# Four-block network on one Trainium2 core: the experts' down product in fp16 pairs, with the gate table and the expert-weight loads moved

## The chip, the cores and the metric

The kernel runs on one core of one Trainium2 chip. The metric is the device time of one execution in microseconds (us); lower is better. Engines: PE (TensorE) multiplies, ACT (ScalarE) and DVE (VectorE) do elementwise work and may read PSUM, POOL (GpSimd) does elementwise work in SBUF and issues indirect DMAs, SP (SyncE) issues plain DMAs.

## The reference

The input is 1024 tokens of 256 columns. Four residual blocks follow each other, each fed with the layer norm of what the one before left: a state-space scan with a gate, a mixture of experts, a cross attention of 32 heads, and a feed-forward with block-quantised weights and activations. Only the second is changed:

```python
# 8 experts, each token goes to its top 2; I = 704, H = 256
for e in range(E):
    h = jax.nn.silu(xf @ w1[e].T) * (xf @ w3[e].T)
    out = out + combine[:, e:e + 1] * (h @ w2[e].T)
```

`combine` holds two weights per token, out of a softmax by an integer table of exponentials.

## The kernel before, in words

After the first block's layer norm, PE forms the router's logits, DVE ranks the tokens, and the token list of each expert is laid out in tiles of 128 rows: `SLOT_TILES` = 23 tiles, each belonging to one expert (`tile_expert`). The normed rows lie in DRAM as an fp16 high and an fp16 low half (`normed_rows`).

**The rounds.** `expert_round(r)` (L842) is the hand-written order of PE, r from 0 to 24. In one round PE does: `turn_h(r-2)` (L821, six fp32 transposes of the gated hidden rows into PSUM), `turn_rows(r)` (L796, four fp16 transposes of the gathered rows, waits for the gather's semaphore `row_in`), `up(r-1)` (L804, 24 fp16 products of 352 columns, waits for `w_placed`, the split weights of its expert), and `down(r-2)` (L830, six fp32 products of 256 columns: hidden rows times `w2`, which stays in fp32). PE's `expert_of` (L793) reads the tile's expert into a register.

**The other engines in a round.** ACT runs `copy_ht` (L1245, two copies of 384 columns from PSUM to SBUF), `copy_rows` (L1234) and `silus` (L1239). DVE runs `gate_h` (L1690, silu times the second product, which waits for the end of `up`), `quants` (L1703, only in rounds 13 to 16 and 18 to 21: one step of the quantisation of each feed-forward weight) and `copy_down` (L1698, 256 columns from PSUM, divided by `WSCALE` = 256, into `yrow`, which SP stores at L450). The tiles `silu_h`, `hbuf` and `ht` are in two buffers each.

**POOL in that stage** has a list of its own (L516 to L553). It gathers rows 0 to 2; gather 3 waits for `gates_done`, because its rows overwrite the exponential table that DVE needs for the gate weights (`lut`, L1676 to L1688). Then come 20 chunks of the up weights of experts 3 to 7, `split_piece` (L497): CAST (L499), subtraction (L501) and COPY (L503), 704 columns each. Behind each of the first nine chunks one more gather is issued (rows 4 to 12). Gathers 13 and 14 come behind the last chunk (L524); then eight tiles of a rotary embedding (L537 to L548), with one gather (rows 15 to 22) behind each. `HELD` = 12 row buffers are held at first, then three are used in turn.

**Order at the start.** DVE's gate table (L1677 on) waits at L1674 for `row_in[0]`, the landing of gather 0. SP loads `w2` for experts 0 to 5 at L434 and L437, waits for gather 0 (L438) and loads experts 6 and 7. `down(0)` waits for all eight loads.

Of the kernel before, what the change touches and what calls it, by code (L numbers as in the profile page):

```python
# [13 lines left out]
P = 128  # L14
B, L, H = 4, 256, 256
# [6 lines left out]
E, I = 8, 704  # L22
IC = I // 2
KI = (I + P - 1) // P
SLOT_TILES = (2 * T + E * (P - 1)) // P
# [46 lines left out]
def need(eng, sem, value):  # L72

    if not isinstance(value, int) or value > 0:
        eng.wait_ge(sem, value)
# [59 lines left out]
def build(nc, x, ctx_t, mix, dt_proj, route, w13, w2, late, ffn_w1, ffn_w2, con, con16, bc_select, ident_b, out,  # L135
# [4 lines left out]
    with ExitStack() as ctx:  # L140
# [3 lines left out]
        def sem(name):  # L144
            return ctx.enter_context(nc.semaphore(name))
# [54 lines left out]
        def col(table, tensor, name, a=0, b=None):  # L200
# [42 lines left out]
        ln_stats, ln_mv, ln_sd, ln_out, ln_chain = map(sem, ("ln_stats", "ln_mv", "ln_sd", "ln_out", "ln_chain"))  # L243
        dve_step, act_step = sem("dve_step"), sem("act_step")
        zero_pad, proj_mm, proj_copied, conv_done, u_done = map(
# [17 lines left out]
            sem, ("stack_zero", "v_copied", "roped", "cast_hi", "stacked", "q_mm", "rope_tab", "sin_done"))  # L263
        k_mm, v_mm, k_saved, v_saved, k_roped, rope_step, sin_signed, stack_ones = map(
            sem, ("k_mm", "v_mm", "k_saved", "v_saved", "k_roped", "rope_step", "sin_signed", "stack_ones"))
        q_raw, pq_step, stacked_late, vst_zero = map(sem, ("q_raw", "pq_step", "stacked_late", "vst_zero"))
        y_saved, skip_ready, pad_zero = sem("y_saved"), sem("skip_ready"), sem("pad_zero")
        gelu_read, f2_last = sem("gelu_read"), sem("f2_last")
        sp_exped, sp_squared = sem("sp_exped"), sem("sp_squared")
        bout_added, bias_step, bias_split, f_rounded, fy_done, f2_rounded = map(  # L270
            sem, ("bout_added", "bias_step", "bias_split", "f_rounded", "fy_done", "f2_rounded"))
        t1_mm, t1_copied, mx_mm, mx_done, s_mm, exp_done, v_unit = map(
# [3 lines left out]
            sem, ("pv_mm", "o_copied", "ot_mm", "o_norm", "at_mm", "at_copied", "wo_mm", "attn_done"))  # L276
        o_rec, fq_chain, f2_chain, hq_ready = map(
            sem, ("o_rec", "fq_chain", "f2_chain", "hq_ready"))
        hq_mm, hq_copied, f1_mm, gelu_done, fq_done, ft_mm, ft_copied, f2_mm, f2_done = map(
# [124 lines left out]
        def _(sp):  # L404
# [10 lines left out]
            if upto >= 2:  # L415
# [227 lines left out]
        def _(pe):  # L643
# [146 lines left out]
            pe.wait_ge(experts_known, 1)  # L790
            pe.wait_ge(pad_zero, 2)
# [29 lines left out]
            def turn_h(i, b):  # L821
                pe.wait_ge(h_done, i + 1)
                need(pe, ht_copied, 2 * i)
                for j in range(KI):
                    last = nc.tensor.transpose(ps[:, 4 + j // 3, (j % 3) * P:(j % 3 + 1) * P],  # L825
                                               hbuf[b][:, j * P:(j + 1) * P], ident)
                    if j % 3 == 2:
                        last.then_inc(ht_mm, 1)

            def down(i, b):  # L830
                e = expert_of(i)
                if isinstance(i, int) and i == 0:
                    pe.wait_ge(in_w2, 16 * E)
                pe.wait_ge(ht_copied, 2 * i + 2)
                need(pe, down_copied, i)
                for j in range(KI):
                    last = mm(ps[:, 7, 0:H], ht[b][:, j, :],  # L837
                              w2s[:, bass.ds(e, 1), j, :].rearrange("p a n -> p (a n)"),
                              start=(j == 0), stop=(j == KI - 1))
                last.then_inc(down_mm, 1)  # L840
# [271 lines left out]
        def _(act):  # L1112
# [126 lines left out]
            def silus(i, b):  # L1239
                act.wait_ge(up_mm, 2 * i + 1)  # L1240
                need(act, h_done, i - 1)
                A(silu_h[b].rearrange("p (h n) -> p h n", h=2), ps[:, 0:2, 0:IC], ACT.Silu,  # L1242
                  scale=1.0 / WSCALE).then_inc(silu_done, 1)

            def copy_ht(i, b):  # L1245
                act.wait_ge(ht_mm, 2 * i + 1)
                need(act, down_mm, i - 1)
                A(ht[b][:, 0:3, :], ps[:, 4, 0:3 * P], ACT.Copy).then_inc(ht_copied, 1)  # L1248
                act.wait_ge(ht_mm, 2 * i + 2)
                A(ht[b][:, 3:6, :], ps[:, 5, 0:3 * P], ACT.Copy).then_inc(ht_copied, 1)  # L1250

            skewed(act, SLOT_TILES, [(2, copy_ht), (0, copy_rows), (1, silus)])
            if upto < 3:
# [137 lines left out]
        def _(dve):  # L1391
# [272 lines left out]

            for b in range(2):
                v.memset(hbuf[b][:, I:KI * P], 0.0).then_inc(pad_zero, 1)
            tx = texp.rearrange("p (i e) -> p i e", e=E)
# [5 lines left out]
            dve.wait_ge(experts_known, 1)  # L1673
            dve.wait_ge(row_in[0], 16)  # L1674

# [6 lines left out]
            link(v.reciprocal(rec_, den))  # L1682
            link(v.tensor_scalar(gate_w[:, 0, :], rec_, 65536.0, None, ALU.mult))
            link(v.tensor_tensor(gate_w[:, 1, :], rec_, ev, ALU.mult))
            dve.wait_ge(sin_done, 1)
# [4 lines left out]
            def gate_h(i, b):  # L1690
                dve.wait_ge(up_mm, 2 * i + 2)
                dve.wait_ge(silu_done, i + 1)
                need(dve, ht_mm, 2 * i - 2)
                v.tensor_tensor(hbuf[b][:, 0:I].rearrange("p (h n) -> p h n", h=2),  # L1694
                                silu_h[b].rearrange("p (h n) -> p h n", h=2), ps[:, 2:4, 0:IC], ALU.mult) \
# [240 lines left out]
```

## Time and profile before

| what | value |
|---|---|
| median of three runs | 614.96 us (610.62 to 615.08) |
| the profiled execution | 610.07 us, its span 608.2 us |
| busy in the span | PE 474.5, DVE 406.5, ACT 341.2, POOL 281.3 us |
| `up` matmuls, L815 | 91.8 us in 552 |
| `down` matmuls, L837 | 63.4 us in 276 |
| POOL's subtraction of a chunk, L501 | 30.5 us in 20 |

The rows below come from one execution. Times are us from the start of the span; a row of the timeline has start, duration, engine, line, operation, shapes and count, and in brackets the idle time before it with what ended it. A row of the chain of waits has start, length and what ran there; that chain is followed back from the last instruction. A row of one line's instructions has minimum/median/maximum in ns.

### The profile page before, as it was taken

Reading aid. Unit: us, or ns where it says so; the run is one execution under the profiler, and the core shown is the slowest. Engines: PE = TensorE matmul, PEld = TensorE weight load, DVE = VectorE, ACT = ScalarE, POOL = GpSimd, SP = SyncE. Lnnn points to the kernel's source line nnn. Section 1 sums busy time; section 2 is a strip of 40 time slices with the busy share of each in tenths; the row PEclk is TensorE's granted clock in tenths of the full one; section 3 lists DMA queues with packets and bytes.
Section 4 is the critical chain, followed back from the end, with each engine's and each line's share of the span. In section 5 each row is a group of like instructions: output and inputs, shape, how many; then the busy total and the mean of one; then the engine's idle time right before and its main releaser. Section 6 shows DMA issues by size and latency. Waiting matters only on the chain.

```text
span 608.2 us, 9624 instructions
## 1 busy us (share of the span) xinstructions
PE 474.5 (78%) x3176; PEld 276.6 (45%) x3176; DVE 406.5 (67%) x588; ACT 341.2 (56%) x496; POOL 281.3 (46%) x274
## 2 busy tenths in 40 slices
PE   3443988788786699999999999087888888985455
PEld 1111333232254377777777777063334333752234
DVE  2879999999987311111443533756888885499996
ACT  1495788788857222322222334936999997116372
POOL 0001788888801499999864001758611112700043
PEclk9565999999996899999999999569999999997597
DMA  8900000000069411102213103400000000000001
GB/s 313 396 4 1 0 2 0 0 1 1 0 249 393 163 51 46 36 18 87 62 36 105 27 24 103 136 23 2 2 2 1 0 0 3 1 1 0 1 26 44
DMA packets 12229, 35.87 MB, mean 59 GB/s; under 512 B 1720, under 2 KB 8000, under 8 KB 10656
## 3 DMA queue, kind: packets, MB, share of 16 engines
q1 hardware_dynamic: 10320, 30.25, 13.3%
q0 software_dynamic: 1872, 5.11, 3.0%
q8 instruction: 25, 0.41, 0.3%
q14 instruction: 12, 0.10, 0.1%
HBM read 30.24 MB, written 5.11 MB: 58 GB/s over the span
## 4 chain that ended last, share of the span: by engine, by line
PE 45%; DVE 14%; ACT 6%; issue 4%; POOL 2%; DMA 2%; ACTq 0%; DVEq 0%; POOLq 0%
PE ps L815 15%; PE ps L837 10%; PE ps L925 4%; ACT work L1320 4%; PE ps L915 3%; PE ps L825 2%; POOL weights L557 2%; PE ps L910 1%; DVE weights L1765 1%; DVE stats L1405 1%; PE ps L1008 1%; DVE weights L1567 1%; PE ps L876 1%; PE ps L935 1%; PE ps L800 1%
## 5 line engine op out<-in xcount | busy, mean ns | idle before, releaser
L482 POOL TENSOR_TENSOR weights<-weights,work 128x1024 f32<-128x1024 f32 x31 | 73.1, 2358 | 74.2 <-DVE weights L1502 73.0
L815 PE MATMUL ps<-weights,work 128*128 x552 | 91.8, 322 | 0.1
L1765 DVE TENSOR_REDUCE weights<-ps 128x1024 f32 (+1 forms) x64 | 78.1, 1226 | 16.0 <-PE ps L910 16.0
L1694 DVE TENSOR_TENSOR work<-work,ps 128x704 f32<-128x704 f32 x23 | 20.4, 888 | 91.0 <-PE ps L815 88.2
L698 PE MATMUL ps<-weights,constants 128*128 128x512 f32 x128 | 62.7, 613 | 17.3 <-POOL weights L482 17.3
L1502 DVE TENSOR_TENSOR_SCAN weights<-weights,ps 128x1024 f32<-128x1024 f32 x32 | 73.2, 2287 | 2.8 <-ACT weights L1162 0.2
L1320 ACT ACTIVATE work<-ps 128x512 f32<-128x512 f32 x128 | 70.1, 601 | 7.9 <-PE ps L915 7.4
L815 PEld LDWEIGHTS ps<-weights,work 128*128 128x128 f16 x552 | 52.8, 97 | 32.9 <-issue 1.4
L837 PE MATMUL ps<-weights,work 128*128 x276 | 63.4, 379 | 0.7 <-ACT work L1250 0.7
L1248 ACT ACTIVATE work<-ps 128x384 f32<-128x384 f32 x23 | 11.3, 491 | 90.9 <-PE ps L825 90.9
L837 PEld LDWEIGHTS ps<-weights,work 128*128 128x128 f32 x276 | 51.5, 189 | 8.3 <-issue 1.0
L915 PE MATMUL ps<-work 32*128 32x256 f16 x256 | 35.7, 276 | 13.9 <-ACT work L1320 12.2
L600 POOL COPY work<-weights 128x256 f32 (+1 forms) x32 | 12.7, 399 | 70.7 <-PE ps L925 70.2
L698 PEld LDWEIGHTS ps<-weights,constants 128*128 128x128 f32 x128 | 22.2, 189 | 47.8 <-POOL weights L482 30.2
L1170 ACT ACTIVATE work<-ps 128x1024 f32<-128x1024 f32 x31 | 31.6, 1020 | 18.8 <-POOL weights L482 12.1
L1162 ACT ACTIVATE weights<-weights 128x1024 f32<-128x1024 f32 x32 | 36.4, 1137 | 5.5 <-DVE weights L1491 5.5
L1496 DVE TENSOR_TENSOR ps<-weights,ps 128x1024 f32<-128x1024 f32 x32 | 38.7, 1209 | 1.1 <-PE ps L676 1.0
L635 POOL TENSOR_TENSOR weights<-weights 128x256 bf16<-128x256 bf16 x6 | 7.4, 1235 | 62.7 <-ACT weights L1382 62.7
L557 POOL DMA_INDIRECT weights<-expert_rows,slots x16 | 15.4, 960 | 44.5 <-DMA expert_rows<-work 39.9
L925 PE MATMUL ps<-work 128*32 128x256 f32 x512 | 34.8, 390 | 0.0
L1242 ACT ACTIVATE work<-ps 128x704 f32<-128x704 f32 x23 | 17.4, 757 | 24.7 <-PE ps L815 24.7
L501 POOL TENSOR_TENSOR weights<-weights,mix_params 128x704 f16<-128x704 f32 x20 | 30.5, 1526 | 1.6
(266 smaller groups left out, 966.2 us busy)
## 6 DMA issues: line engine op xcount, KB each, us to landing
weights<-in_w SPq DMA_DIRECT2D x8, 1408.0 KB, 13.8
weights<-in_w SPq DMA_DIRECT2D x8, 768.0 KB, 9.4
expert_rows<-work SPq DMA_DIRECT2D x23, 128.0 KB, 1.7
work<-in_ffn_w SPq DMA_DIRECT2D x2, 1024.0 KB, 5.2
weights<-in_late SPq DMA_DIRECT2D x1, 1536.0 KB, 7.2
resid<-in_x SPq DMA_DIRECT2D x1, 1024.0 KB, 8.6
weights<-in_bc_select SPq DMA_DIRECT2D x1, 1024.0 KB, 10.7
normed_rows<-work SPq DMA_DIRECT2D x2, 512.0 KB, 7.5
```

The costliest lines, as they stand in the source:

```text
L482: nc.gpsimd.tensor_tensor(state[k % 4], state[k % 4], crow[k % 2], ALU.mult).then_inc(prod_done, 1)
L698: last = mm(ps[:, 6 + h, :], ident, state[k % 4][:, h * 512:(h + 1) * 512], start=False, stop=(n == NST - 1))
L815: last = mm(ps[:, 2 * m + h, 0:IC], xgt[b][:, (2 * px + k) * P:(2 * px + k + 1) * P], w13h[:, bass.ds(e, 1), m, k, h * IC:(h + 1) * IC, pw ...
L837: last = mm(ps[:, 7, 0:H], ht[b][:, j, :], w2s[:, bass.ds(e, 1), j, :].rearrange("p a n -> p (a n)"), start=(j == 0), stop=(j == KI - 1))
L915: return mm(ps[:, 4 + j % 2, t * L:(t + 1) * L], qkt[b][r, (2 + t) * P:(3 + t) * P], qkt[(b + 3) % TURN][r, 4 * P:6 * P], start=(t == 0), ...
L925: last = mm(ps[j * HS:(j + 1) * HS, 7, 0:L], vu[b % 2][:, t, j * HS:(j + 1) * HS], pexp[b % 2][:, (j * 2 + t) * L:(j * 2 + t + 1) * L], st ...
L1162: A(decay[k % 4], dts[:, d, :], ACT.Exp, scale=acoef[:, n + d * NST:n + d * NST + 1]) \
L1170: A(crow[k % 2], ps[:, 4:6, :], ACT.Copy).then_inc(c_copied, 1)
L1320: A(pexp[b % 2][:, 2 * j * L:2 * (j + 1) * L], ps[:, 4 + j % 2, :], ACT.Exp, scale=float(1.0 / np.sqrt(HD))).then_inc(exp_done, 1)
L1496: v.tensor_tensor(u_b, dtu[:, k // NST, :], u_b, ALU.mult).then_inc(drive_done, 1)
L1502: v.tensor_tensor_scan(state[k % 4], decay[k % 4], driven(k).rearrange("p a n -> p (a n)"), 0.0, ALU.mult, ALU.add).then_inc(scan_done, 1)
L1765: v.tensor_reduce(rows[:, 2 * half:2 * half + 2, :, 24], ps[:, 2 * half:2 * half + 2, :].rearrange("p j (t k) -> p j t k", t=2), AX.X, ALU ...
```

## The change

- `down` multiplies in fp16. The hidden rows and `w2` are each split into a high and a low fp16 part. Six products of 512 columns take the high rows times [high, low] weights side by side; six of 256 columns take the low rows times the high weights.
- The split of `w2` is done anew for each row tile. ACT writes the high part (`round_w2`, two instructions of 768 columns, first in its round), DVE the low part (`rest_of_w2`, two `scalar_tensor_tensor` of 768 columns, first in its round; both inputs in SBUF). Both engines now read the tile's expert into a register. The target `w2_parts` is one buffer: `round_w2(i)` waits for `down(i-1)`.
- `copy_ht` writes the high rows in fp16; DVE adds `rest_of_ht` (two of 384 columns, one input in PSUM). `copy_down` becomes a reduction over 512 columns of PSUM.
- `silu_h`, `hbuf` and `ht` have one buffer each. The waits on `h_done`, `ht_mm`, `down_mm` move up by one tile.
- DVE's gate table no longer waits for gather 0. `round_w2` waits for `gates_done` before its first tile.
- SP holds back `w2` of experts 4 to 7 until gather 0 has landed, where it held back 6 and 7.
- The `w2` wait of `down(0)` moves to ACT and DVE. The gate weights absorb the factor 1/`WSCALE`. Unused semaphores go.

```diff
-        silu_h = [c(I) for _ in range(2)]
-        hbuf = [c(KI * P) for _ in range(2)]
+        silu_h = c(I)
+        hbuf = c(KI * P)
+        ht_high, ht_low = (c(KI * P, F16).rearrange("p (j s) -> p j s", j=KI) for _ in range(2))
...
-        ht = [c(KI * P).rearrange("p (j s) -> p j s", j=KI) for _ in range(2)]
+        w2_parts = c(KI * 2 * H, F16).rearrange("p (j a n) -> p j a n", j=KI, a=2)
+        w2_high, w2_low = w2_parts[:, :, 0, :], w2_parts[:, :, 1, :]
...
-                for e in range(1, E - 2):
+                for e in range(1, E - 4):
                     load_w2(e)
                 sp.wait_ge(row_in[0], 16)
-                for e in range(E - 2, E):
+                for e in range(E - 4, E):
                     load_w2(e)
...
             def turn_h(i, b):
                 pe.wait_ge(h_done, i + 1)
-                need(pe, ht_copied, 2 * i)
+                need(pe, ht_rest, 2 * i)
...
             def down(i, b):
-                e = expert_of(i)
-                if isinstance(i, int) and i == 0:
-                    pe.wait_ge(in_w2, 16 * E)
                 pe.wait_ge(ht_copied, 2 * i + 2)
+                pe.wait_ge(w2_rest, 2 * i + 2)
                 need(pe, down_copied, i)
                 for j in range(KI):
-                    last = mm(ps[:, 7, 0:H], ht[b][:, j, :],
-                              w2s[:, bass.ds(e, 1), j, :].rearrange("p a n -> p (a n)"),
-                              start=(j == 0), stop=(j == KI - 1))
+                    mm(ps[:, 7, :], ht_high[:, j, :], w2_parts[:, j].rearrange("p a n -> p (a n)"), start=(j == 0),
+                       stop=False, skip_group_check=True)
+                pe.wait_ge(ht_rest, 2 * i + 2)
+                for j in range(KI):
+                    last = mm(ps[:, 7, 0:H], ht_low[:, j, :], w2_high[:, j, :], start=False, stop=(j == KI - 1),
+                              skip_group_check=True)
                 last.then_inc(down_mm, 1)
...
+            def round_w2(i, b):
+                if isinstance(i, int) and i == 0:
+                    act.wait_ge(in_w2, 16 * E)
+                    act.wait_ge(gates_done, 1)
+                    act.wait_ge(experts_known, 1)
+                e = act.value_load(tile_expert[0:1, bass.ds(i, 1)], min_val=0, max_val=E - 1)
+                need(act, down_mm, i)
+                for h in range(2):
+                    A(w2_high[:, 3 * h:3 * h + 3, :],
+                      w2s[:, bass.ds(e, 1), 3 * h:3 * h + 3, :].rearrange("p a j n -> p (a j) n"), ACT.Copy,
+                      scale=WSCALE).then_inc(w2_rounded, 1)
-            skewed(act, SLOT_TILES, [(2, copy_ht), (0, copy_rows), (1, silus)])
+            skewed(act, SLOT_TILES, [(2, round_w2), (2, copy_ht), (0, copy_rows), (1, silus)])
...
             dve.wait_ge(experts_known, 1)
-            dve.wait_ge(row_in[0], 16)
...
+            def rest_of_w2(i, b):
+                if isinstance(i, int) and i == 0:
+                    dve.wait_ge(in_w2, 16 * E)
+                e = dve.value_load(tile_expert[0:1, bass.ds(i, 1)], min_val=0, max_val=E - 1)
+                need(dve, down_mm, i)
+                for h in range(2):
+                    dve.wait_ge(w2_rounded, 2 * i + (h + 1))
+                    v.scalar_tensor_tensor(out=w2_low[:, 3 * h:3 * h + 3, :],
+                                           in0=w2s[:, bass.ds(e, 1), 3 * h:3 * h + 3, :]
+                                           .rearrange("p a j n -> p (a j) n"), scalar=WSCALE,
+                                           in1=w2_high[:, 3 * h:3 * h + 3, :], op0=ALU.mult, op1=ALU.subtract) \
+                        .then_inc(w2_rest, 1)
+            def rest_of_ht(i, b):
+                for h in range(2):
+                    dve.wait_ge(ht_copied, 2 * i + (h + 1))
+                    v.scalar_tensor_tensor(out=ht_low[:, 3 * h:3 * h + 3, :],
+                                           in0=ps[:, 4 + h, 0:3 * P].rearrange("p (j s) -> p j s", j=3),
+                                           scalar=1.0 / WSCALE, in1=ht_high[:, 3 * h:3 * h + 3, :], op0=ALU.mult,
+                                           op1=ALU.subtract).then_inc(ht_rest, 1)
             def copy_down(i, b):
...
-                v.tensor_scalar(yrow[b], ps[:, 7, 0:H], 1.0 / WSCALE, None, ALU.mult).then_inc(down_copied, 1)
+                v.tensor_reduce(yrow[b], ps[:, 7, :].rearrange("p (a n) -> p n a", a=2), AX.X, ALU.add) \
+                    .then_inc(down_copied, 1)
-            skewed(dve, SLOT_TILES, [(1, gate_h), (1, quants), (2, copy_down)], peel=SLOT_TILES)
+            skewed(dve, SLOT_TILES, [(2, rest_of_w2), (2, rest_of_ht), (1, gate_h), (1, quants), (2, copy_down)], peel=SLOT_TILES)
```

## Rows read from the trace of the kernel before

**Rows 1.** Chain of waits, one round (r = 11): start, length, what.
```profile
276.79 0.66 PE ps L825 x6
277.45 0.22 PE ps L800 x4
277.67 3.73 PE ps L815 x24
281.40 2.59 PE ps L837 x12
```

**Rows 2.** Busy by stretch: PE, PEld, DVE, ACT, POOL, then clock, DMA.
```profile
238.00:258.00 20.00, 20.00 (x130) 15.36 (x129) 3.94 (x6) 5.61 (x12) 18.31 (x19) 1.00 0.14 41
```

**Rows 3.** Chain of waits, later stage: eight bf16 products of 256 columns.
```profile
601.32 0.88 PE ps L1102 x8
```

**Rows 4.** Instructions of three lines, ns min/median/max.
```profile
L1183 ACT ACTIVATE work<-weights x12: 782/782/792, 66.0 to 153.7; 128x704 f16<-128x704 f32 x12
L1484 DVE SCALAR_TENSOR_TENSOR weights<-weights x6: 1218/1224/1226, 37.9 to 47.9; 128x1024 f32<-128x1024 f32 x6
L1694 DVE TENSOR_TENSOR work<-work,ps x23: 886/889/889, 209.1 to 367.8; 128x704 f32<-128x704 f32 x23
```

**Rows 5.** Timeline of POOL from gather 3 to gather 13.
```profile
206.58 0.94 POOL L511 DMA_INDIRECT constants<-normed_rows,token_of_slot  x1 [7.14 <-DVE work L1688]
...
240.38 0.78 POOL L499 CAST mix_params<-weights 128x704 f16<-128x704 f32 x1
241.24 1.53 POOL L501 TENSOR_TENSOR weights<-weights,mix_params 128x704 f16<-128x704 f32 x1
242.83 0.98 POOL L503 COPY weights<-mix_params 128x704 f16<-128x704 f16 x1
244.08 0.99 POOL L511 DMA_INDIRECT work<-normed_rows,token_of_slot  x1 [0.27 <-POOL weights L503]
...
249.77 0.78 POOL L499 CAST mix_params<-weights 128x704 f16<-128x704 f32 x1
...
288.34 0.99 POOL L511 DMA_INDIRECT rope_scratch<-normed_rows,token_of_slot  x1 [0.27 <-POOL weights L503]
```

**Rows 6.** Timeline of PE: the transposes of row tile 13.
```profile
291.67 0.39 PE L800 MATMUL ps<-constants,rope_scratch 128*128 128x128 f16 x4
```

**Rows 7.** DVE and POOL against each other: timeline rows, and line L545.
```profile
L545 POOL TENSOR_TENSOR constants<-normed,signed_sin x8: 515/518/2657, 292.0 to 331.5; 128x128 f32<-128x128 f32 x8
...
304.07 2.28 DVE L1596 TENSOR_TENSOR work<-work,dt_proj 128x2048 f32<-128x2048 f32 x1
...
577.35 0.69 DVE L1851 TENSOR_SCALAR weights<-weights 128x2048 bf16<-128x2048 bf16 x1
...
585.76 1.70 POOL L635 TENSOR_TENSOR weights<-weights 128x256 bf16<-128x256 bf16 x1 [1.89 <-ACT weights L1382]
...
586.98 1.04 DVE L1851 TENSOR_SCALAR weights<-weights 128x2048 bf16<-128x2048 bf16 x1
```

**Rows 8.** Timeline of DVE: the gate table's first instruction.
```profile
201.31 1.23 DVE L1677 TENSOR_TENSOR work<-constants,work 128x1032 f32<-128x1032 f32 x1 [5.45 <-DMA work<-normed_rows,token_of_slot]
```

**Rows 9.** Timeline of PE: `up(1)`, after an idle stretch.
```profile
211.16 5.50 PE L815 MATMUL ps<-weights,work 128*128 x24
```

**Rows 10.** Timeline of DVE: first quantisation step of both weights, with `copy_down` behind.
```profile
296.87 2.28 DVE L1567 TENSOR_REDUCE dt_proj<-work 128x64 f32<-128x2048 f32 x1
...
301.47 0.42 DVE L1701 TENSOR_SCALAR work<-ps 128x256 f32<-128x256 f32 x1
...
332.84 2.28 DVE L1567 TENSOR_REDUCE dt_proj<-work 128x64 f32<-128x2048 f32 x1
...
336.07 0.42 DVE L1701 TENSOR_SCALAR work<-ps 128x256 f32<-128x256 f32 x1
```

**Rows 11.** Chain of waits: the last two `down` products.
```profile
367.74 2.59 PE ps L837 x12
...
371.72 2.87 PE ps L837 x12
```

More of the change, by code:

```diff
@@ L276, in build @@
             sem, ("pv_mm", "o_copied", "ot_mm", "o_norm", "at_mm", "at_copied", "wo_mm", "attn_done"))
-        o_rec, fq_chain, f2_chain, hq_ready = map(
-            sem, ("o_rec", "fq_chain", "f2_chain", "hq_ready"))
+        o_rec, f2_chain, hq_ready = map(
+            sem, ("o_rec", "f2_chain", "hq_ready"))
         hq_mm, hq_copied, f1_mm, gelu_done, fq_done, ft_mm, ft_copied, f2_mm, f2_done = map(
@@ L790, in _ @@
             pe.wait_ge(experts_known, 1)
-            pe.wait_ge(pad_zero, 2)
+            pe.wait_ge(pad_zero, 1)
             def expert_of(i):
@@ L822, in turn_h @@
                 pe.wait_ge(h_done, i + 1)
-                need(pe, ht_copied, 2 * i)
+                need(pe, ht_rest, 2 * i)
                 for j in range(KI):
                     last = nc.tensor.transpose(ps[:, 4 + j // 3, (j % 3) * P:(j % 3 + 1) * P],
-                                               hbuf[b][:, j * P:(j + 1) * P], ident)
+                                               hbuf[:, j * P:(j + 1) * P], ident)
                     if j % 3 == 2:
@@ L1240, in silus @@
                 act.wait_ge(up_mm, 2 * i + 1)
-                need(act, h_done, i - 1)
-                A(silu_h[b].rearrange("p (h n) -> p h n", h=2), ps[:, 0:2, 0:IC], ACT.Silu,
+                need(act, h_done, i)
+                A(silu_h.rearrange("p (h n) -> p h n", h=2), ps[:, 0:2, 0:IC], ACT.Silu,
                   scale=1.0 / WSCALE).then_inc(silu_done, 1)
@@ L1246, in copy_ht @@
                 act.wait_ge(ht_mm, 2 * i + 1)
-                need(act, down_mm, i - 1)
-                A(ht[b][:, 0:3, :], ps[:, 4, 0:3 * P], ACT.Copy).then_inc(ht_copied, 1)
+                need(act, down_mm, i)
+                A(ht_high[:, 0:3, :], ps[:, 4, 0:3 * P], ACT.Copy, scale=1.0 / WSCALE).then_inc(ht_copied, 1)
                 act.wait_ge(ht_mm, 2 * i + 2)
-                A(ht[b][:, 3:6, :], ps[:, 5, 0:3 * P], ACT.Copy).then_inc(ht_copied, 1)
-            skewed(act, SLOT_TILES, [(2, copy_ht), (0, copy_rows), (1, silus)])
+                A(ht_high[:, 3:6, :], ps[:, 5, 0:3 * P], ACT.Copy, scale=1.0 / WSCALE).then_inc(ht_copied, 1)
+            def round_w2(i, b):
[4 more added lines that the diff above has]
+                e = act.value_load(tile_expert[0:1, bass.ds(i, 1)], min_val=0, max_val=E - 1)
+                need(act, down_mm, i)
+                for h in range(2):
[3 more added lines that the diff above has]
+            skewed(act, SLOT_TILES, [(2, round_w2), (2, copy_ht), (0, copy_rows), (1, silus)])
             if upto < 3:
@@ L1663, in _ @@
             v.tensor_copy(token_of[:], ps[:, 7, 0:SLOT_TILES]).then_inc(tokens_known, 1)
-            for b in range(2):
-                v.memset(hbuf[b][:, I:KI * P], 0.0).then_inc(pad_zero, 1)
+            v.memset(hbuf[:, I:KI * P], 0.0).then_inc(pad_zero, 1)
             tx = texp.rearrange("p (i e) -> p i e", e=E)
@@ L1682, in _ @@
             link(v.reciprocal(rec_, den))
-            link(v.tensor_scalar(gate_w[:, 0, :], rec_, 65536.0, None, ALU.mult))
-            link(v.tensor_tensor(gate_w[:, 1, :], rec_, ev, ALU.mult))
+            link(v.tensor_scalar(gate_w[:, 0, :], rec_, 65536.0 / WSCALE, None, ALU.mult))
+            link(v.scalar_tensor_tensor(out=gate_w[:, 1, :], in0=rec_, scalar=1.0 / WSCALE, in1=ev, op0=ALU.mult,
+                                        op1=ALU.mult))
             dve.wait_ge(sin_done, 1)
@@ L1692, in gate_h @@
                 dve.wait_ge(silu_done, i + 1)
-                need(dve, ht_mm, 2 * i - 2)
-                v.tensor_tensor(hbuf[b][:, 0:I].rearrange("p (h n) -> p h n", h=2),
-                                silu_h[b].rearrange("p (h n) -> p h n", h=2), ps[:, 2:4, 0:IC], ALU.mult) \
+                need(dve, ht_mm, 2 * i)
+                v.tensor_tensor(hbuf[:, 0:I].rearrange("p (h n) -> p h n", h=2),
+                                silu_h.rearrange("p (h n) -> p h n", h=2), ps[:, 2:4, 0:IC], ALU.mult) \
                     .then_inc(h_done, 1)
+            def rest_of_w2(i, b):
[17 more added lines that the diff above has]
+                                           op1=ALU.subtract).then_inc(ht_rest, 1)
             def copy_down(i, b):
```

12 lines of the change are left out of this document (7 added, 5 removed).

## The prediction

> **What bounds the kernel now.** I read the chain of waits first. In the expert stage it is PE alone, round after round [rows 1]: `turn_h` 0.66, `turn_rows` 0.22, `up` 3.73, `down` 2.59, in all 7.20 us, and nothing between. The table by stretch says the same: PE 20.00 us busy of 20.00 at the full clock (1.00, which is 2.4 GHz), with DVE at 3.94 and ACT at 5.61 [rows 2]. So time taken from PE counts, and DVE and ACT have room. The same row holds the warning: POOL is busy 18.31 of 20.
>
> So I read POOL's timeline next [rows 5]. From gather 3 at 206.58 to gather 13 at 288.34 it works without a pause: 81.8 us for twenty chunks. With a gather behind it a chunk takes 4.70 us (240.38 to 245.08), without one (288.34 - 249.77) / 11 = 3.5 us. Gather 13 stands behind the last chunk, and PE begins to transpose its rows at 291.67 [rows 6], 3.3 us after the issue, just when PE's own work gets there. In this kernel POOL and PE reach tile 13 together. Whatever shortens PE's rounds before tile 13 is worth nothing unless POOL gets there sooner too.
>
> **The change on PE.** Eight bf16 products of 256 columns take 0.88 us, 0.110 each, weight loads included [rows 3]. 512 columns I price as two of these, 0.22. The new `down` is 6 x 0.22 + 6 x 0.110 = 1.98 us against 2.59: 0.61 saved per tile, 14.0 us over 23 tiles if nothing else moved. The round becomes 6.59 us.
>
> **What it adds on ACT and DVE.** From 704 columns in 0.889 and 1024 in 1.224 [rows 4], DVE costs 1.05 ns per further column: 0.96 us for each 768-column half of `rest_of_w2`, 0.55 for each half of `rest_of_ht`, 0.69 for the new `copy_down`. ACT's halves of 768 are 0.782 x 768/704 = 0.85. Count from the end of `down(i-1)`, which frees the one weight buffer. ACT has rounded both halves at 1.7 and turned the hidden rows by 2.7. DVE has its `copy_down` at 0.7, the low weights at 0.9 + 2 x 0.96 = 2.8, the low hidden rows at 3.9. PE comes to `down(i)` at 0.66 + 0.22 + 3.73 = 4.61. So the new chain is hidden with 1.8 us to spare. `gate_h` runs from 4.61 to 5.5, and PE's next `turn_h` is at 6.59, so the single `hbuf` and `silu_h` cost nothing either. The register loads on ACT and DVE stand where both wait for `down` anyway; uncovered, they come out of the 1.8. Behind ACT's new wait stand `copy_ht`, `copy_rows` and `silus`; the last is due first, and it has until the end of `up`.
>
> **What it does to POOL.** This is the step that decides. Two rows show how DVE and POOL stand to each other [rows 7]. A POOL subtraction that takes 0.52 us took 2.66 when a DVE instruction with two SBUF inputs (2.28 us) began with it: it was held for 2.14, all but 0.14 of the DVE time. And the other way: DVE's L1851 took 1.04 in place of 0.69, beginning at 586.98 while a POOL instruction ran until 587.46. Each waits until the other's instruction is over. In the rounds before, no DVE instruction has two SBUF inputs (`gate_h` and `copy_down` read PSUM), so POOL runs free. The new `rest_of_w2` reads `w2` and `w2_high`, both in SBUF, twice a tile. Each one holds POOL for 0.96 - 0.14 = 0.82 us.
>
> Twelve tiles (0 to 11) are rounded before gather 13 can be issued: 24 holds, at most 19.7 us. A hold that falls into a gather's issue (1.27 us of each 4.70) costs less; going through the phases of a chunk, I get 0.9 us per tile while gathers stand between (6.4 tiles, 5.8 us) and two full holds less the gaps, 1.5, afterwards (5.6 tiles, 8.4 us). Sum 14.2 us. The rows show only a subtraction held. If CAST and COPY are not, only the 1.53 us of L501 can be hit, and I put the holds at 3 us in all; if nothing in a chunk is held, 0. I take 14.2, since the nearest row shows a POOL instruction that reads SBUF held whole, and CAST and COPY read SBUF too.
>
> The Trainium skill speaks to this: GPSIMD Engine Reference, section 2 (Architecture), says that GpSimd's cores have one read and one write port into SBUF, both shared with the Vector engine, and section 1 (Specifications) that they contend with Vector instructions that have two SBUF inputs. By that rule one-input CAST and COPY would be held as well; the trace has no overlap that shows it. By the rows alone, read narrowly, the kernel would come out at rival A's time; by the rule, at the forecast's.
>
> **What moves.** The gate table no longer waits the 5.45 us for gather 0 [rows 8], so gather 3 and POOL's list start 5.45 us sooner (POOL sat idle 7.14 before it [rows 5]). If the table holds up the issue of gathers 0 to 2 that runs beside it, about 1 us of this is lost; that is in the range. The four `w2` loads held back leave the queue freer for gather 0, so PE may start earlier, but PE then only waits longer at tile 13: nothing. Four loads instead of two now follow gather 0, and `round_w2(0)`, with ACT's round behind it, waits for the last; that too falls before tile 13. The up weights stay far from due: the reference's routing gives the experts 4, 3, 2, 2, 2, 2, 2, 2 tiles, so expert 3, whose chunks are done near 226, is first used by `up(9)`, near 270.
>
> **The sum**, against the profiled execution (610.07):
> - Gather 13: -5.45 + 14.2 = 8.8 us later. PE, eleven `down` ahead (6.7 us), comes to tile 13 at about 285 and waits until 300.4.
> - After 15 us of idling the next `up` is slow. `up(1)` took 5.50 after an idle stretch [rows 9] against 3.73: +1.7 (0 to 3.7).
> - Twelve `down` (tiles 11 to 22) after the wait: -12 x 0.61 = -7.3.
> - Quantisation rounds: the first step keeps DVE from 296.87 to 301.47, 4.60 us, and 3.23 for the second weight [rows 10]. `gate_h` ends at 5.5, the step at 10.1, `copy_down` at 10.8, the low weights at 12.7, where PE wants them at 6.59 + 4.61 = 11.2: 1.5 late, and 0.2 for the second weight. The 2.28 us steps fit bare (10.4), but not behind a late round or a POOL wait. Bare about 2, at most 5; I take 3.5.
> - The last `down` has no `up` to hide behind. Before, it began 371.72 - 370.33 = 1.39 after `down(21)` [rows 11]; now 2.8. With the longer `copy_down`: +1.7.
>
> Sum: 8.8 + 1.7 - 7.3 + 3.5 + 1.7 = +8.4, so 618.5 us on that execution. It lies 4.9 us (0.8%) under the median of 614.96; on the median the sum is 623.4. Two of the three runs stand near 615, so I take 622.
>
> **The rivals.**
> A. POOL keeps nearly its pace (CAST and COPY are not held). Gather 13 comes at -5.45 + 3 = -2.45, the rest as above: -2.45 + 1.7 - 7.3 + 3.5 + 1.7 = -2.9, or 612. For it: no row shows a one-input POOL instruction held. Against it: they use SBUF like the others.
> B. The other side, clearly faster: POOL is not held in a chunk at all, and the quantisation steps and the clock cost nothing. Gather 13 then sets -5.45, and -5.45 - 7.3 + 1.7 = -11.1, or 604. It decides from a loss on POOL under 5.45 us. Against it: a held instruction of 2.66 us [rows 7].
> C. DVE becomes the bound of the rounds after tile 13: its two halves wait for POOL's rotary instructions and for the register load, and the low weights come later than 4.61. With 0.7 us in each of ten rounds, 8.4 + 7 = +15, or 630. For it: DVE's L1851 waited 0.35; against: 1.8 us of room.
>
> **How the numbers follow.** Forecast 0.57 (own range 616 to 628: holds of 9 to 19.7 us, quantisation 2 to 5), A 0.23, B 0.07, C 0.13. The range 607 to 631 leaves out B, the lower part of A and the upper half of C. One per cent (about what a measurement of this kernel can tell) is 6.1 us: slower begins at 621.1, faster below 608.8. Slower: C and three fifths of the forecast, 0.47. Faster: B and two fifths of A, 0.17. Within: the rest, 0.36.
>
> **What would show it.** Right: L501's successor and its neighbours lengthened by up to 0.8 us wherever `rest_of_w2` runs; PE idle some 15 us before the transposes of tile 13, released by a gather's DMA; `down` near 2.0 us a tile; rounds of 6.6 us after that except for the first quantisation steps; POOL's gather 3 near 201. Wrong: chunk instructions of unchanged length, no PE idling at tile 13, or gaps before `down` in every round.

## The result, and the profile after

The changed kernel takes 622.73 us (median of four runs, 622.47 to 622.85), the kernel before in the same comparison 613.49 us (610.62 to 615.08). The ratio is 1.0144, with a 95% interval of 1.0101 to 1.0188; by the medians the change costs 9.2 us. The profiled execution took 622.84 us with a span of 621.0, against 610.07 and 608.2 before.

First the chain of waits of the changed kernel: gather 13 and what follows it, the first round with a quantisation step, a plain round, and the last two `down` (start, length, what ran; L819 is `up`, L840 and L844 the two halves of `down`, L829 `turn_h`, L804 `turn_rows`).

```profile
295.57 0.96 POOL weights L507
...
296.81 2.78 DMA rope_scratch<-normed_rows,token_of_slot
299.59 0.05 issue
299.63 0.61 PE ps L804 x4
300.24 0.35 issue
300.60 6.15 PE ps L819 x24
306.75 1.29 PE ps L840 x6
308.04 0.66 PE ps L844 x6
...
313.30 0.90 issue
314.20 1.46 PE ps L840 x6
...
358.30 3.74 PE ps L819 x24
362.04 1.29 PE ps L840 x6
363.33 0.66 PE ps L844 x6
363.99 0.66 PE ps L829 x6
364.64 0.22 PE ps L804 x4
...
376.21 0.67 PE ps L844 x6
...
378.95 0.96 DVE work L1724
...
380.00 2.24 PE ps L840 x6
382.24 1.29 PE ps L844 x6
```

A plain round ([rows 1] before) is now 3.74 + 1.29 + 0.66 + 0.66 + 0.22 = 6.57 us in place of 7.20: `down` takes 1.95 instead of 2.59. That part of the change does what it says. But in the rounds before tile 13 the chain no longer runs over PE. It runs over POOL's chunks (the 0.96 us COPY at 295.57 is the last of them) into gather 13, then over its DMA to PE. And at the end stands a `down` that waits for DVE's `rest_of_w2` (L1724).

Next the timeline of the changed kernel, POOL with one DVE row, and PE's transposes of tile 13 (start, length, engine, line, operation, shapes; in brackets the idle time before and what ended it).

```profile
201.76 0.94 POOL L515 DMA_INDIRECT constants<-normed_rows,token_of_slot  x1 [0.86 <-DVE work L1706]
...
216.38 1.35 POOL L515 DMA_INDIRECT work<-normed_rows,token_of_slot  x1 [0.27 <-POOL weights L507]
...
221.84 2.96 DVE L1724 SCALAR_TENSOR_TENSOR work<-weights,work 128x768 f16<-128x768 f16 x2 [0.49 <-ACT work L1267]
...
222.42 1.56 POOL L503 CAST mix_params<-weights 128x704 f16<-128x704 f32 x1
224.06 2.13 POOL L505 TENSOR_TENSOR weights<-weights,mix_params 128x704 f16<-128x704 f32 x1
...
237.63 1.58 POOL L507 COPY weights<-mix_params 128x704 f16<-128x704 f16 x1
...
296.81 0.99 POOL L515 DMA_INDIRECT rope_scratch<-normed_rows,token_of_slot  x1 [0.27 <-POOL weights L507]
...
299.63 0.61 PE L804 MATMUL ps<-constants,rope_scratch 128*128 128x128 f16 x4 [10.73 <-DMA rope_scratch<-normed_rows,token_of_slot]
```

POOL's list from gather 3 to gather 13 is 296.81 - 201.76 = 95.05 us; before it was 81.76 [rows 5]. It starts 4.82 us sooner and ends 8.47 us later. PE has been idle for 10.73 us when the rows of tile 13 land, and begins them 7.96 us later than before [rows 6]. All three chunk instructions are seen lengthened beside `rest_of_w2`: a CAST of 1.56 in place of 0.78, a subtraction of 2.13 in place of 1.53, a COPY of 1.58 in place of 0.98.

The same by line, over the whole stage: minimum/median/maximum in ns.

```profile
L503 POOL CAST mix_params<-weights x20: 775/777/1559, 202.7 to 292.6; 128x704 f16<-128x704 f32 x20
L505 POOL TENSOR_TENSOR weights<-weights,mix_params x20: 1517/1532/2134, 203.6 to 294.0; 128x704 f16<-128x704 f32 x20
L507 POOL COPY weights<-mix_params x20: 964/984/1586, 205.2 to 295.6; 128x704 f16<-128x704 f16 x20
L1724 DVE SCALAR_TENSOR_TENSOR work<-weights,work x46: 946/1282/2279, 214.0 to 378.9; 128x768 f16<-128x768 f16 x46
```

Medians hide it: a chunk instruction has its old length unless it is hit, so the maxima are the ones to read. DVE pays too: its own instruction needs 0.95 us; over the stage its median is 1.28, and 1.65 over the 24 ahead of gather 13.

Last the busy times by stretch of the changed kernel (start:end, its length, then busy time and count of PE, PEld, DVE, ACT, POOL, then granted clock, DMA share, GB/s).

```profile
238.00:258.00 20.00, 19.66 (x138) 12.86 (x136) 16.42 (x19) 10.41 (x18) 18.52 (x16) 1.00 0.14 41
...
300.60:306.75 6.15, 6.15 (x25) 3.30 (x26) 0.00 (x0) 1.12 (x2) 5.27 (x8) 0.61 0.09 25
...
380.00:383.50 3.50, 3.50 (x13) 1.86 (x14) 0.83 (x2) 0.00 (x0) 0.00 (x0) 0.57 0.02 5
...
413.50:443.50 30.00, 25.01 (x212) 13.72 (x215) 17.30 (x22) 18.46 (x33) 18.52 (x36) 0.81 0.00 1
```

Against [rows 2], DVE went from 3.94 to 16.42 busy and ACT from 5.61 to 10.41 in the same 20 us, while POOL, as busy as before, got through 16 instructions in place of 19. The next two lines show PE after an idle stretch: the `up` after the 10.73 us wait runs at a granted clock of 0.61, where 1.00 is 2.4 GHz and 0.50 is 1.2, and takes 6.15 in place of 3.73; the last `down`, after its wait of 2.48 us for DVE, runs at 0.57. The last line belongs to a later stage and is taken up below.

### The profile page after: what moved, and what is told of

It is laid out like the page before. It is cut to its first block, busy times and chain, and to the rows that moved or that the text cites. A ratio compares the mean times of both kernels' runs of the same rounds, so it can differ in the third digit from the quotient of the medians.

```text
span 621.0 us, 9827 instructions
## 1 busy us (share of the span) xinstructions
PE 469.8 (76%) x3176; PEld 254.1 (41%) x3176; DVE 492.1 (79%) x679; ACT 372.8 (60%) x543; POOL 298.6 (48%) x274
## 4 chain that ended last, share of the span: by engine, by line
PE 30%; POOL 17%; DVE 15%; ACT 5%; issue 5%; DMA 2%; DVEq 0%; ACTq 0%; POOLq 0%
PE ps L819 7%; POOL weights L505 6%; PE ps L931 4%; POOL weights L507 4%; ACT work L1339 4%; POOL mix_params L503 3%; PE ps L921 3%; PE ps L840 3%; POOL weights L561 2%; DVE weights L1807 2%; POOL work L515 2%; PE ps L916 1%; PE ps L844 1%; DVE stats L1424 1%; PE ps L1108 1%
## 5 line engine op out<-in xcount | busy, mean ns | idle before, releaser
L819 PE MATMUL ps<-weights,work 128*128 x552 | 91.7, 322 | 0.8 <-ACT work L1243 0.5
L1267 ACT ACTIVATE work<-weights 128x768 f16 x46 | 36.3, 836 | 81.5 <-PE ps L844 74.7
L1724 DVE SCALAR_TENSOR_TENSOR work<-weights,work 128x768 f16<-128x768 f16 x46 | 60.8, 1361 | 14.4 <-ACT work L1267 13.5
L819 PEld LDWEIGHTS ps<-weights,work 128*128 128x128 f16 x552 | 53.3, 97 | 32.7 <-issue 1.7
L604 POOL COPY work<-weights 128x256 f32 (+1 forms) x32 | 12.8, 401 | 71.3 <-PE ps L931 70.8
L921 PE MATMUL ps<-work 32*128 32x256 f16 x256 | 36.1, 281 | 13.9 <-ACT work L1339 12.3
L840 PE MATMUL ps<-work 128*128 128x512 f16 x138 | 35.5, 395 | 10.6 <-DVE work L1724 7.3
L505 POOL TENSOR_TENSOR weights<-weights,mix_params 128x704 f16<-128x704 f32 x20 | 34.7, 1735 | 1.6
L515 POOL DMA_INDIRECT work<-normed_rows,token_of_slot x13 | 14.5, 1116 | 36.5 <-DVE token_of_slot L1682 29.1
```

Source lines behind the costliest of these rows:

```text
L505: nc.gpsimd.tensor_tensor(chunks_h[:, i, :, 1], chunks[:, i, :], rounded_late, ALU.subtract) .then_inc(w_lo, 1)
L819: last = mm(ps[:, 2 * m + h, 0:IC], xgt[b][:, (2 * px + k) * P:(2 * px + k + 1) * P], w13h[:, bass.ds(e, 1), m, k, h * IC:(h + 1) * IC, pw ...
L840: mm(ps[:, 7, :], ht_high[:, j, :], w2_parts[:, j].rearrange("p a n -> p (a n)"), start=(j == 0), stop=False, skip_group_check=True)
L921: return mm(ps[:, 4 + j % 2, t * L:(t + 1) * L], qkt[b][r, (2 + t) * P:(3 + t) * P], qkt[(b + 3) % TURN][r, 4 * P:6 * P], start=(t == 0), ...
L1724: v.scalar_tensor_tensor(out=w2_low[:, 3 * h:3 * h + 3, :], in0=w2s[:, bass.ds(e, 1), 3 * h:3 * h + 3, :] .rearrange("p a j n -> p (a j) n ...
```

## The experiments

Theory: `rest_of_w2` reads two SBUF operands, and while it runs POOL's chunk instructions stand, so that gather 13 and tile 13 come late. Rivals: the two engines don't hold each other up and the loss lies in PE's new waits; or the moved loads or the gate table cost it.

**The holds taken away, all else kept.** The second input of `rest_of_w2` comes from PSUM instead of SBUF; the kernel then leaves out the subtraction of the high weights.

```diff
-                                           in1=w2_high[:, 3 * h:3 * h + 3, :], op0=ALU.mult, op1=ALU.subtract) \
-                        .then_inc(w2_rest, 1)
+                                           in1=ps[:, 7, 0:H].unsqueeze(1).broadcast_to([P, 3, H]), op0=ALU.mult,
+                                           op1=ALU.subtract).then_inc(w2_rest, 1)
```

> The changed kernel, with one edit: rest_of_w2 subtracts 256 columns of PSUM bank 7 in place of w2_high, so that its DVE instructions have one input in SBUF and one in PSUM. Number, size and order of the instructions stay; left out is the subtraction of the high weights. Theory (the two SBUF inputs hold POOL): the chunk instructions on POOL are back at 0.78, 1.53 and 0.98 us in every chunk, gather 13 is issued near 283.5 (296.8 in the changed kernel), PE's wait of 10.7 us before the transposes of tile 13 is gone and with it the slow up behind it (2.4 us), and the kernel takes 609 to 611 us (622.7 before the edit). Rival (the loss comes from single buffers and the longer chain on ACT and DVE, and POOL is late for another reason): the time stays within 2 us of 622.7.

Measured: 604.85 us (604.06 to 606.24), ratio to the kernel before 0.9857 (0.9809 to 0.9905). Its rows by line, as above:

```profile
L503 POOL CAST mix_params<-weights x20: 775/777/778, 202.2 to 279.4; 128x704 f16<-128x704 f32 x20
L505 POOL TENSOR_TENSOR weights<-weights,mix_params x20: 1518/1528/1539, 203.0 to 280.3; 128x704 f16<-128x704 f32 x20
L507 POOL COPY weights<-mix_params x20: 964/979/995, 204.6 to 281.9; 128x704 f16<-128x704 f16 x20
L1724 DVE SCALAR_TENSOR_TENSOR work<-weights,ps x46: 941/947/955, 213.2 to 362.7; 128x768 f16<-128x768 f32 x46
```

and its timeline at gather 13:

```profile
283.12 0.99 POOL L515 DMA_INDIRECT rope_scratch<-normed_rows,token_of_slot  x1 [0.27 <-POOL weights L507]
...
285.93 0.40 PE L804 MATMUL ps<-constants,rope_scratch 128*128 128x128 f16 x4 [0.78 <-DMA rope_scratch<-normed_rows,token_of_slot]
287.36 3.89 PE L819 MATMUL ps<-weights,work 128*128 x24 [1.03 <-issue]
```

With one operand out of SBUF no instruction of either engine is lengthened any more: minimum and maximum agree within 0.04 us, on POOL and on DVE. POOL's list from gather 3 (at 201.22) to gather 13 is 81.90 us, the 81.76 of the kernel before again. So the holds cost 95.05 - 81.90 = 13.2 us. The whole gain, 17.9, is larger than I expected. The profiles show the rest of it: the `up` at tile 13 is back at the full clock (3.89 in place of 6.15, 2.3 us), and so is the last `down` (1.46 + 0.67 in place of 2.24 + 1.29, 1.4 us). These 1.4 us can't be booked to the holds: the last `down` waits for DVE as long as before (2.47 us), and this time the clock stayed at 1.00. The rival, a loss in PE's waits, would have left the time as it was.

**The holds alone, on the kernel before.** Two dummy DVE instructions of 768 columns with two SBUF inputs, in each of the first twelve tiles.

```diff
+            def hold_pool(i, b):
...
+                for h in range(2):
+                    v.scalar_tensor_tensor(out=w2q[:, 3 * h:3 * h + 3, :], in0=w2s[:, 0, 3 * h:3 * h + 3, :], scalar=1.0,
+                                           in1=w2s[:, 1, 3 * h:3 * h + 3, :], op0=ALU.mult, op1=ALU.subtract) \
+                        .then_inc(dve_step, 1)
...
-            skewed(dve, SLOT_TILES, [(1, gate_h), (1, quants), (2, copy_down)], peel=SLOT_TILES)
+            skewed(dve, SLOT_TILES, [(2, hold_pool), (1, gate_h), (1, quants), (2, copy_down)], peel=SLOT_TILES)
```

> The kernel before, with two DVE instructions of 768 columns and two SBUF inputs added per tile for tiles 0 to 11, written to a tile that is not yet in use. Nothing waits for them but DVE's own later work. Theory: POOL's chunks are held as in the changed kernel (13.3 us up to gather 13), gather 13 is issued near 301.5, PE idles some 13 us at tile 13 and its next up is slow by 2 us: 626 to 630 us, 13 to 16 above the kernel before. Rival (DVE has room for 1.9 us a round, as it was busy 3.9 of 20): within 2 us of the kernel before.

Measured: 627.75 us (626.83 to 629.46), ratio 1.0220 (1.0172 to 1.0268). Its timeline:

```profile
207.52 0.94 POOL L511 DMA_INDIRECT constants<-normed_rows,token_of_slot  x1 [7.54 <-DVE work L1688]
...
302.47 0.99 POOL L511 DMA_INDIRECT rope_scratch<-normed_rows,token_of_slot  x1 [0.27 <-POOL weights L503]
...
305.29 0.61 PE L800 MATMUL ps<-constants,rope_scratch 128*128 128x128 f16 x4 [13.98 <-DMA rope_scratch<-normed_rows,token_of_slot]
```

Work whose result nobody reads, on an engine with room, off the chain of waits, makes the kernel 2% slower. POOL's list takes 302.47 - 207.52 = 94.95 us, the same as in the changed kernel to 0.1 us. The cost of the holds is thus shown from both sides, taken away and put in alone. Both inputs are fp32 here, and one is fp16 in the changed kernel, so the type of the second input is not what does it.

**Gathers 13 and 14 moved ahead**, behind the tenth and the eleventh chunk; the holds stay.

```diff
-                if i - NSCAN < HELD - 3:
+                if i - NSCAN < HELD - 1:
                     gather_rows(4 + i - NSCAN)
-            for i in range(HELD + 1, HELD + TURNED):
-                gather_rows(i)
```

> The changed kernel, with gathers 13 and 14 issued behind the tenth and eleventh chunk in place of behind the twentieth; POOL is held as much as in the changed kernel. Theory (the time is lost at gather 13 alone): no wait of PE before tile 13 (10.7 us) and no slow up behind it (2.4 us); tile 15, whose gather now comes behind the first rotary tile near 301, is waited for by 1 to 2 us; 610 to 613 us. Rival (the single buffers and the DVE chain set the pace of the rounds anyway): the rounds after tile 13 stretch, and no more than 5 of the 13 us come back, 618 or more.

Measured: 611.83 us (608.18 to 615.02), ratio 0.9969 (0.9940 to 0.9998). Nothing waits at tile 13 any more: its transposes begin at 287.22 without a gap, and the gain over the changed kernel is 10.9 us. It is the place of the gather that turned POOL's delay into time. The wait of 1 to 2 us that I had expected at tile 15 did not come; the chain meets another in the very next round:

```profile
302.07 2.72 PE L838 MATMUL ps<-work 128*128 128x512 f16 x6 [3.52 <-DVE work L1722]
```

That is `down(12)`, waiting for the low weights behind the first quantisation step. In the changed kernel the wait in that place is only 0.90: there the step begins at 307.59, when POOL is past its chunks, and DVE is through with it after 3.23 us. Here it begins at 293.39, two of its instructions are held by POOL's last chunk (the last section shows the same in the next kernel), and it takes 5.23.

**Gather 15 moved ahead too, and the later ones by one tile.**

```diff
+            gather_rows(HELD + TURNED)
             for t in range(NT):
...
-                gather_rows(HELD + TURNED + t)
+                if t < NT - 1:
+                    gather_rows(HELD + TURNED + 1 + t)
```

> As the kernel with gathers 13 and 14 early, with gather 15 also moved ahead of the first rotary tile, and each later gather one tile earlier. There the transposes of tile 15 followed at once on PE's own work (gather 15 issued at 302.8, transposes at 307.2), since down(12) had waited 3.5 us for DVE. Theory (the gathers no longer bind, the first quantisation step does): no change within 1.5 us of that kernel's 611.8. Rival (gather 15 still binds): 2 us or more faster, 610 or less.

Measured: 612.48 us (610.16 to 615.36), ratio 0.9986 (0.9955 to 1.0016): no change, as expected. Gather 15 isn't the bound; `down(12)` waits 3.68 us for DVE again, and the round of the second quantisation 2.37.

**In addition the first quantisation step cut in two**, over two rounds, with the second weight's load one tile later.

```diff
                 if step == 0:
                     dve.wait_ge((in_ffnw, in_ffn2)[m], 16)
-                    mx_scales(fw_scr, raw)
+                    link(v.tensor_reduce(fw_scr[0], raw, AX.X, ALU.max, apply_absolute_value=True))
                 elif step == 1:
+                    mx_scales_of(fw_scr)
+                elif step == 2:
...
-                    if 0 <= i - QUANT_FROM - 5 * m < 4:
+                    if 0 <= i - QUANT_FROM - 5 * m < 5:
```

> As the kernel with gathers 13 to 15 early, with the first quantisation step cut in two (the reduction of 2.28 us in one round, its four small instructions in the next), so that each weight takes five rounds. Theory (the first step keeps DVE too long in one round, and down waits for it): the wait of 3.5 us before down(12) falls below 1 us and the slow products behind it are gone: 606 to 609 us, below both kernels. Rival (POOL's holds of DVE or the single buffers make the waits): no gain over 611.8.

Measured: 609.41 us (602.97 to 611.40), ratio 0.9937 (0.9908 to 0.9967), just above what I expected, and 3.1 below the step before it. No wait for DVE is named in those rounds now; what is left ahead of `down` is 0.49, 1.44, 0.39 and 0.22, and 2.48 for DVE ahead of the last one.

**The gate table waits for gather 0 again**, all else as in the changed kernel.

```diff
             dve.wait_ge(experts_known, 1)
+            dve.wait_ge(row_in[0], 16)
```

> The changed kernel, with DVE's gate table waiting for gather 0 again. In the changed kernel the table began at 196.3 and gather 0 landed near 199.4. Theory (POOL's list from gather 3 to gather 13 sets the end): the list begins 3.1 us later and the whole kernel ends 3 us later, 625 to 626.5 us. Rival (another chain sets the end, the list has slack): no change within 1 us.

Measured: 619.24 us (616.41 to 620.42), ratio 1.0081 (1.0047 to 1.0115). That is a miss: I expected slower, and it is 3.5 us faster. In the expert stage it went the way I had expected, POOL's list starting 3.3 us later (205.04):

```profile
302.00 0.61 PE L804 MATMUL ps<-constants,rope_scratch 128*128 128x128 f16 x4 [16.07 <-DMA rope_scratch<-normed_rows,token_of_slot]
```

PE waits 16.07 in place of 10.73 and begins tile 13 at 302.00, 2.4 us later. The last `down` ends at 384.70, only 1.2 us later, since the stretches that follow a wait ran at a higher clock than in the changed kernel: the `up` at tile 13 took 5.25 in place of 6.15, the last `down` 2.13 in place of 3.53. The waits for DVE in between were 1.1 longer. The 3.5 us come from behind the stage, where no instruction differs: from that end to the end of the span it has 617.3 - 384.7 = 232.6 us, the changed kernel 621.0 - 383.5 = 237.5. The expectation left that part out; I come back to it below.

**The loads held back as before**, only experts 6 and 7.

```diff
-                for e in range(1, E - 4):
+                for e in range(1, E - 2):
                     load_w2(e)
                 sp.wait_ge(row_in[0], 16)
-                for e in range(E - 4, E):
+                for e in range(E - 2, E):
```

> The changed kernel, with only the loads of experts 6 and 7 held back, as in the kernel before. Theory (POOL's list sets the end of the stretch before tile 13, PE waits 10.7 us there): gather 0 lands some 2 us later and up(0) begins as much later, and none of it reaches the end: the last down ends within 1 us of 383.5, the time within 2 us of 622.7. Rival (PE's start counts): 2 to 2.5 us later throughout, 624.5 to 625.5.

Measured: 620.06 us (619.92 to 622.70), ratio 1.0114 (1.0060 to 1.0168), 2.7 under the changed kernel, where I had expected no more than 2. The wait of 4.77 us that `down(0)` had for DVE is gone, and the rows of tile 0 come later instead (`up(0)` begins at 204.99, where it was 200.78). Either way PE then waits at tile 13. Its last `down` ends at 385.3, 1.8 us later than in the changed kernel, which I had expected within 1; but 1.4 of that was there when gather 0 was issued (197.73, against 196.30), before the loads could matter. Again the rest is shorter (618.2 - 385.3 = 232.9). So in this kernel the moved loads decide nothing that these runs can tell.

**The two moves alone**, on the kernel before: gate table early, four loads held back, `down` in fp32.

```diff
-                for e in range(1, E - 2):
+                for e in range(1, E - 4):
...
-                for e in range(E - 2, E):
+                for e in range(E - 4, E):
...
             dve.wait_ge(experts_known, 1)
-            dve.wait_ge(row_in[0], 16)
```

> The kernel before, with the two moves alone: the gate table without its wait for gather 0, and four w2 loads held back in place of two; down stays in fp32. Theory: gather 0 lands some 2 us sooner, PE starts its rounds so much sooner, POOL comes to gather 13 about 5 us sooner and so does not bind: 2 us faster than the kernel before (1 to 3). Rival (PE is bound elsewhere, or the table slows the first gathers): no change within 0.5 us or slower.

Measured: 607.04 us (604.38 to 607.64), ratio 0.9880 (0.9826 to 0.9934): more than expected, and faster than both kernels. Its timeline of PE at the start:

```profile
201.96 3.89 PE L815 MATMUL ps<-weights,work 128*128 x24 [0.45 <-ACT work L1237]
...
209.51 3.90 PE L815 MATMUL ps<-weights,work 128*128 x24
```

Gather 0 was issued 1.8 us later in this execution (197.60, 195.79 before), and still `up(0)` begins 0.86 sooner, 4.4 us behind the issue where it was 7.0. Both first `up` run at the full clock (1.00): `up(0)` takes 3.89 in place of 4.66, `up(1)` 3.90 in place of 5.50 [rows 9]. That is 2.4 us of the gain, and that the moves bring it is not shown: with the step cut in two, `up(0)` took 3.89 as well, and `up(1)`, after the same 2.33 us of idling, 5.50. The last `down` ends at 371.28, 3.3 us sooner than before, or 5.1 counted from the issue of gather 0. Gather 13 is out at 284.93 and holds nobody up. In the same measure the changed kernel's last `down` is 383.53 - 371.28 = 12.3 us later than this one's (13.6 from the issue of gather 0), and that is what the fp16 pairs as built cost. With the holds gone (the first experiment, 365.90, gather 0 at 195.75) they would be 5.4 us ahead, 3.5 from the issue of gather 0, in a kernel that leaves out one subtraction.

## Why the prediction was right, and where it was off

The forecast was 622, and the measured median is 622.73. The mechanism is the one forecast: holds on POOL, gather 13 late, PE idle at tile 13. That the number came within 0.7 us is in part luck: the sum gave 618.5 on the profiled execution, which measured 622.84, and 623.4 on the median, and 622 was chosen between them. The sum was made against the profiled execution, so it is checked there.

- **The holds** were put at 14.2 us and measured 13.3 (95.05 - 81.76), 13.2 by the first experiment. Up to gather 12 the list lost 5.9 (5.8 was forecast), behind it 7.4 (8.4). The step that the narrow reading left open is settled: CAST and COPY are held as the subtraction is, up to 0.78 and 0.60 us each. (The held POOL instruction of [rows 7], L545, is a product of two SBUF tensors and not a subtraction; nothing in the sum hangs on that.) Rival A falls. Rival B, which needed a loss on POOL under 5.45 us, falls with it. The Trainium skill (GPSIMD Engine Reference, section 1, Specifications) says that POOL contends with a DVE instruction that has two SBUF inputs, without telling POOL's operations apart. The trace agrees: with one of the two inputs moved to PSUM, nothing is lengthened.
- **The start of the list** was put at -5.45. Gather 3 came 4.82 sooner, or 5.33 counted from the issue of gather 0 (196.30, 195.79 before). The loss of about 1 us that I had allowed for did not reach the list: gather 1's issue does take 1.90 in place of 0.94, but POOL then still waits 0.86 for the gate table ahead of gather 3 (the bracket at 201.76). Together tile 13 began 7.96 us late; 8.8 was predicted.
- **PE's arrival at tile 13** was put at about 285; it was 299.63 - 10.73 = 288.9. I had counted the rounds before tile 13 as undisturbed. `down(0)` waited 4.77 us, because the last held-back load landed late and ACT's and DVE's split of the weights comes behind it, and four rounds had waits of 0.15 to 0.57. The wait at tile 13 was 10.7 in place of 15, and the end unmoved, since POOL sets it.
- **The slow `up`** was put at +1.7 and measured 6.15 - 3.73 = +2.4. In these executions the price does not grow with the wait: after 10.73 us of idling 6.15, after 12.67 (the loads held back as before) 5.92, after 16.07 (the gate table late) 5.25.
- **`down`** was put at 1.98 and measured 1.95; twelve of them give -12 x 0.64 = -7.7 for the -7.3 of the sum.
- **The quantisation rounds** were put at +3.5. The waits are 0.90, 0.45, 0.45 and 0.28, in all 2.1 us, and the first products behind each take 0.17 longer: 2.8 in all. The first step, from which I had most, took DVE 3.23 us and not the 4.60 of [rows 10]. Its small instructions (309.90 to 310.78) happened to meet no POOL instruction on tensors, of which one ended at 309.85 and the next began at 311.34; in the kernel before POOL's rotary instructions held them (the last section). The sum took 4.60 for the length of the step itself; that it came out shorter is luck of the timing.
- **The last `down`** was put at 1.7 later. Between the end of `down(21)` and its start lie 380.00 - 376.88 = 3.1 us, where there were 1.39: +1.7. What I had not counted is that it runs near the low clock after this wait, 3.53 in place of 2.87 [rows 11]. The wait does not settle that: behind the same 2.48 us the last `down` takes 2.13 at a clock of 1.00 with the gate table late and with the step cut in two, and 3.76 at 0.55 with the loads held back as before.

The end of the last `down` moved from 374.59 to 383.53, +8.9 us, and the sum gave +8.4; the terms are off by 0.4 to 0.9 each, in both directions. Rival C, with DVE as the bound in every round after tile 13, is not what happened: a plain round is 6.57 us with no wait in it.

One term was not in the sum. From the last `down` to the end of the span the profile before has 233.6 us and the profile after 237.5: +3.9, in code that the change doesn't touch. The granted clock of a stretch of 30 us there, which begins 30 us after the last `down`, differs. Of the kernel before:

```profile
404.60:434.60 30.00, 24.43 (x240) 13.02 (x238) 19.13 (x21) 20.20 (x37) 20.82 (x40) 0.92 0.01 2
```

It is 0.92 there and 0.81 in the changed kernel. Over the ten profiles, one execution each:

| kernel | rest after the last `down`, us | granted clock in that stretch |
|---|---|---|
| gate table late | 232.6 | 0.89 |
| loads held back as before | 232.9 | 0.89 |
| gathers ahead, step cut in two | 233.3 | 0.89 |
| two moves alone | 233.4 | 0.92 |
| before | 233.6 | 0.92 |
| holds alone | 236.3 | 0.83 |
| no second SBUF input | 236.9 | 0.83 |
| after | 237.5 | 0.81 |
| gathers 13, 14 ahead | 238.0 | 0.81 |
| gathers 13 to 15 ahead | 239.0 | 0.73 |

Time and clock go together, up to 6.4 us. These are single executions, and not all are typical: the one with the step cut in two took 602.97 us, where its kernel's median is 609.41, the two with gathers ahead took 615.02 and 615.36, where the medians are 611.83 and 612.48. So a row does not tell what its edit does to that stage. What sets the clock in that stage isn't shown: it follows neither the fp16 pairs nor the holds. It is where the miss on the late gate table arose, and 3.9 of the 12.8 us by which the profiled execution rose. The medians rose by 9.2: the profiled execution before took 610.07, where its kernel's median is 613.49, so the 3.9 can't be booked to the change.

## What to carry to other kernels

Before putting a DVE instruction with two SBUF inputs into a stage, look at what POOL has there and who waits for POOL: the room on DVE is not the price. If one operand can come from PSUM, the hold is gone (here 17.9 us in all, with one subtraction left out); if not, the transfer that waits behind POOL's list can be moved ahead in it (10.9 us). And when a change has several parts, measure them apart: the two small moves alone give 607.04 us, and the large edit beside them hid that.

## What I had not expected of the hardware

- The hold goes both ways in the same stage. `rest_of_w2` needs 0.95 us, and ahead of gather 13, beside POOL's chunks, its median is 1.65 and its longest 2.28.
- The issue of an indirect DMA is lengthened too: of gathers 4 to 12 six take 0.99 us, and 1.35 the three that begin while `rest_of_w2` is under way (216.38 above). With that operand in PSUM gathers 4 to 12 all take 0.99. I had counted a gather's issue as time in which a hold costs less.
- A small DVE instruction with one input can be held as well. In the kernel with gathers 13 to 15 ahead, two instructions of 64 columns of the first quantisation step, which take 0.20 and 0.19 us in the changed kernel, stand until POOL's instruction is over. Its timeline, DVE and POOL:

```profile
295.95 1.59 POOL L505 TENSOR_TENSOR weights<-weights,mix_params 128x704 f16<-128x704 f32 x1
296.18 1.41 DVE L1589 TENSOR_SCALAR dt_proj<-dt_proj 128x64 int32<-128x64 int32 x1
...
297.60 0.97 POOL L507 COPY weights<-mix_params 128x704 f16<-128x704 f16 x1
297.62 1.00 DVE L1591 TENSOR_SCALAR dt_proj<-dt_proj 128x64 f32<-128x64 f32 x1
```

  Each ends 0.05 us after POOL's (297.59 and 297.54, 298.62 and 298.57). It need not be a chunk: in the kernel before, where the chunks were over, the same step ran beside POOL's rotary instructions:

```profile
300.05 0.52 POOL L545 TENSOR_TENSOR constants<-normed,signed_sin 128x128 f32<-128x128 f32 x1
300.05 0.57 DVE L1570 TENSOR_SCALAR dt_proj<-dt_proj 128x64 int32<-128x64 int32 x1
...
300.65 0.73 POOL L546 TENSOR_TENSOR normed<-mix_params,constants 128x256 f32<-128x256 f32 x1
300.65 0.78 DVE L1572 TENSOR_SCALAR dt_proj<-dt_proj 128x64 f32<-128x64 f32 x1
```

  These end 0.05 us after POOL's as well (300.62 and 300.57, 301.43 and 301.38). So the step took 4.60 us there, where the second weight's, which met no such instruction, took 3.23 [rows 10]. The Trainium skill (GPSIMD Engine Reference, section 1, Specifications) counts a DVE instruction in a 2-port mode among those that contend; that these ran in one, no row shows.
